# Weights of the last two layers fetched in 256 KB pieces, one per expert tile, and prepared four slots later

### What does this kernel compute?

```python
x = x + L0_attn(layernorm(x))     # 16 heads, 8 key/value heads, rope, softmax
x = x + L0_ffn(layernorm(x))      # 8 experts, the best 2 of each token, plus a shared one
x = x + L1_attn(layernorm(x))     # linear attention: needs W_in, W_out, their biases
x = x + L1_ffn(layernorm(x))      # ternary weights:

gamma = mean(abs(w))              # over the whole matrix, so all of w must have been read
wq = clip(round(w / (gamma + 1e-8)), -1, 1)
y = (sigmoid(x @ w1q.T) * (x @ w2q.T)) @ w3q.T
```

### Which lines change?

The five loads of the weights no longer start together in slot 3. The rope table and the biases go first. Then `w_b` comes in four pieces of 512 columns (256 KB) in slots 3 to 6, `tern12` in six pieces in slots 7 to 12, `tern3` in three pieces in slots 13 to 15. A load that is split counts on the same semaphore as before, which is waited for at 16 per piece. The copies of biases and `w_b` keep their slots. The absolute sums on ACT move from slots 12 to 15 to slots 16 to 19, those on DVE from 14 and 15 to 17 and 18, the thresholds and ternary weights three slots later, the PE matmul of the sums from slot 16 to slot 20. Nothing else is touched.

```diff
@@ ACT, prep()
-                act.dma_start(wb_raw[:, :], w_b).then_inc(c_in["b1"], 16)
-                act.dma_start(t12[:, :], tern12).then_inc(c_in["b2"], 16)
-                act.dma_start(t3[:, :], tern3).then_inc(c_in["b3"], 16)
                 act.dma_start(cs1[:, :], rope1).then_inc(c_in["b4"], 16)
                 act.dma_start(br_f[:, :], brows).then_inc(c_in["b4"], 16)
-                yield
-                for _ in range(4):
-                    yield
+
+                for i in range(4):
+                    c = slice(i * 512, (i + 1) * 512)
+                    act.dma_start(wb_raw[:, c], w_b[:, c]).then_inc(c_in["b1"], 16)
+                    yield
+                pieces = iter(range(2 * TW // 512))
+
+                def load_t12():
+                    i = next(pieces)
+                    c = slice(i * 512, (i + 1) * 512)
+                    act.dma_start(t12[:, c], tern12[:, c]).then_inc(c_in["b2"], 16)
+
+                load_t12()
+                yield
                 act.wait_ge(c_in["b4"], 32)
                 ops.activation(br_h[:, :], br_f[:, 0:4 * D], ACT.Copy).then_inc(setup_r, 1)
                 ops.activation(sel_r[:, :], br_f[:, 4 * D:4 * D + P], ACT.Copy).then_inc(setup_r, 1)
-                act.wait_ge(c_in["b1"], 16)
+                act.wait_ge(c_in["b1"], 64)
                 for i in range(4):
+                    load_t12()
                     c = slice(i * 512, (i + 1) * 512)
                     ops.activation(wb_hi[:, c], wb_raw[:, c], ACT.Copy).then_inc(q_hi, 1)
                     yield
-                act.wait_ge(c_in["b2"], 16)
+                load_t12()
+                yield
+                for i in range(3):
+                    c = slice(i * 512, (i + 1) * 512)
+                    act.dma_start(t3[:, c], tern3[:, c]).then_inc(c_in["b3"], 16)
+                    yield
+                act.wait_ge(c_in["b2"], 96)
                 for j in range(2):
@@ DVE, prep()
-                dve.wait_ge(c_in["b3"], 16)
+                for _ in range(3):
+                    yield
+                dve.wait_ge(c_in["b3"], 48)
@@ PE, prep()
-                for _ in range(13):
+                for _ in range(17):
                     yield
                 pe.wait_ge(q_abs, 6)
```

### What does the profiler show before the change?

One profiled execution on the slowest core, in us unless ns is written; L12 is line 12 of the kernel. 1 busy time (PEld: TensorE's weight loads), 2 busy tenths in 40 slices (PEclk: granted clock), 3 DMA queues, 4 the chain that ended last, 5 costly groups with the idle time before them and its releaser, 6 DMA issues.

```text
span 681.4 us, 10447 instructions
## 1 busy us (share of the span) xinstructions
PE 531.3 (78%) x3558; PEld 428.2 (63%) x3558; DVE 404.9 (59%) x981; ACT 292.4 (43%) x617; POOL 281.8 (41%) x417
## 2 busy tenths in 40 slices
PE   3365978889888888887775397999906899999976
PEld 2243545656556564756465387989804788888875
DVE  2353364767677585756344364796515788888643
ACT  2404436373636455462511035755502455455432
POOL 3706152462627264540304323343157776654300
PEclk9657778999999899998996687999957999999988
DMA  8600000010100001010100075444351111110000
GB/s 292 246 0 17 1 2 32 1 62 2 48 17 24 25 13 37 1 48 2 47 15 17 21 247 163 113 110 112 98 191 46 35 51 40 38 31 14 16 16 31
DMA packets 31347, 39.56 MB, mean 58 GB/s; under 512 B 9632, under 2 KB 27552, under 8 KB 30400
## 3 DMA queue, kind: packets, MB, share of 16 engines
q1 hardware_dynamic: 26016, 25.31, 11.0%
q0 software_dynamic: 4432, 9.33, 5.3%
q10 hardware_dynamic: 848, 4.26, 1.6%
HBM read 27.25 MB, written 11.51 MB: 57 GB/s over the span
## 4 chain that ended last, share of the span: by engine, by line
PE 57%; DVE 16%; ACT 11%; DMA 5%; POOL 4%; issue 4%; ACTq 1%; SPq 0%; DVEq 0%; POOLq 0%
PE bank_c L1371 5%; DVE nmx L944 4%; PE bank_s L1271 4%; ACT pT L727 4%; PE bank_p L1271 3%; PE bank_c L1353 3%; PE bank_s L1402 3%; PE bank_c L1275 3%; PE bank_c L1276 3%; PE bank_c L1277 3%; PE bank_g L1275 2%; PE bank_c L1652 2%; PE bank_g L1276 2%; PE bank_g L1277 2%; PE bank_c L1653 2%
## 5 line engine op out<-in xcount | busy, mean ns | idle before, releaser
L727 ACT ACTIVATE pT<-bank_s 128x512 f32<-128x512 f32 x128 | 69.5, 595 | 41.5 <-PE bank_s L1402 40.7
L944 DVE TENSOR_REDUCE nmx<-bank_c 128x2 f32<-128x512 f32 x80 | 55.1, 689 | 46.7 <-PE bank_c L1371 40.3
L493 POOL TENSOR_TENSOR rt<-raw,rope_sb 128x384 f32<-128x384 f32 x16 | 16.1, 1004 | 122.6 <-ACT raw L666 109.3
L594 POOL DMA_INDIRECT xt<-h_rows,tb_x x39 | 37.7, 967 | 65.9 <-DMA tb_x<-row_ids 39.1
L1371 PE MATMUL bank_c<-kT,qT 64*128 64x256 f32 x160 | 44.4, 361 | 25.4 <-DVE nmx L944 20.7
L1371 PEld LDWEIGHTS bank_c<-kT,qT 64*128 64x128 f32 x160 | 26.6, 208 | 51.3 <-DVE nmx L944 36.1
L1402 PE MATMUL bank_s<-qT,kT 64*128 64x512 f32 x128 | 38.3, 525 | 9.9 <-ACT pT L727 5.5
L885 DVE TENSOR_TENSOR mh_lo<-bank_s,mh_hi 128x512 fp32r<-128x512 f32 (+1 forms) x42 | 27.3, 651 | 28.8 <-ACT mh_hi L656 20.3
L603 POOL DMA_INDIRECT yg<-y_rows,row x32 | 31.9, 998 | 23.3 <-DMA y_rows<-yt 14.7
L1353 PE MATMUL bank_c<-pT,vv 128*32 128x256 f32 x512 | 38.2, 420 | 1.3 <-ACT pT L727 1.2
L578 POOL DMA_INDIRECT row_ids<-tok,pos x32 | 32.0, 1000 | 9.2 <-issue 8.6
(11 more groups left out here) (303 smaller groups left out, 1769.0 us busy)
## 6 DMA issues: line engine op xcount, KB each, us to landing
y_rows<-yt SPq DMA_DIRECT2D x39, 128.0 KB
we_raw<-in_w_e SPq DMA_DIRECT2D x4, 1216.0 KB, 13.5
xL<-in_x SPq DMA_DIRECT2D x8, 256.0 KB, 2.8
xW<-in_x SPq DMA_DIRECT2D x8, 256.0 KB
h_rows<-hB SPq DMA_DIRECT2D x8, 256.0 KB
x_mid<-xW SPq DMA_DIRECT2D x8, 256.0 KB, 2.1
xB<-x_mid SPq DMA_DIRECT2D x8, 256.0 KB
out_y<-xB SPq DMA_DIRECT2D x8, 256.0 KB, 2.1
```

Source lines behind the costliest of these rows:

```text
L594: ops.indirect_dma_start(xt[i % 4][:, :], None, h_d[:, :], bass.IndirectOffsetOnAxis(ap=tb_x[:, i:i + 1], axis=0)).then_inc(m_in[i % 4], 16)
L727: ops.activation(probs(a, h, tc), bS[h], ACT.Exp).then_inc(a_exp, 1)
L944: ops.tensor_reduce(dst, first_bank(u).rearrange("p (st n) -> p st n", st=NT), AX.X, ALU.max, negate=True).then_inc(a_max, 1)
```

### How fast was the old version?

| | before |
|---|---|
| median of three runs | 677.25 us |
| profiled execution | 683.19 us |
| its span, first to last instruction | 681.4 us |
| mean granted TensorE clock | 0.894 of full speed |
| PE / DVE / ACT / POOL busy | 78% / 59% / 43% / 41% |
| DMA, bytes moved | 39.56 MB |

### What did the forecast say?

A 512-byte row-number transfer among the burst of weights was taken to bound this stretch of phase M; 7.3 + 1.0 - 1.9 - 0.3 = 6.1 us off 677.25 gave 671.2 us, range 667.0 to 676.3.

### Faster or slower?

New time over old: 0.9938, so faster.

The changed kernel took 674.52 us, the median of 20 runs, against 678.09 for the kernel before in 20 runs beside it. The ratio is 0.9938, 95% interval 0.9916 to 0.9960: faster by 4.2 us (2.7 to 5.7). One of the changed kernel's 20 runs, the profiled one with 680.99 us, counts as slow and is left out of the ratio; the medians alone stand 3.6 us apart. Forecast were 671.2 us and a gain of 6.1.

What follows compares the result with a forecast made beforehand.

Steps and rivals of the forecast that it cites:

- the signs named for being right: Slot 9: no row wait; numbers 2-3.5 us; clock 1.00; slot 10: `mh_lo` wait 1-1.5 us; slot 11 about 6 us sooner.
- The burst goes: Slots 9 and 10 lose their wait for rows and the slow clock behind it: gain 7.3 us.
- the bias copies lose their cover: Bias copies in slots 8 and 9, no longer hidden by PE's standstill, make PE wait: loss 1.9 us.
- Rival 1: Uncovered work hides after all, ACT's lateness absorbed or slots 9 to 11 short as plain: 669.0 us; chance 0.26.
- Slot 3 issues three loads: Two fewer load issues on ACT shrink PE's wait for `mh_lo` in slot 5: gain 1.0 us.
- The traffic of the pieces costs nothing, covered by 2.46 us of room: Delay to row numbers and gathers while pieces are in flight stays within the spare 2.46 us: cost nothing.
- the issues: Ten more load issues on ACT, one per slot, cost 0.1 each in slots 9 to 11: loss 0.3 us.
- The bound of 1.7 us: A piece adds at most 0.83 us to each of two transfers, numbers and gather: 1.7 together.
- rival 3: Row numbers stay late in slots 3 to 15, costing a quarter of the lateness per slot: 684.7 us; chance 0.05.
- Later sums, thresholds and ternary weights: Same instructions and slot lengths three or four slots further on, ternary slots ending in slot 29: cost nothing.
- Rival 2: Pieces queue one behind the other, DVE waits for `tern3` in slot 17 some 5 us: 676.2 us; chance 0.07.
- Rival 4: Late numbers had another cause or pieces delay them as much; only slot 5 improves, by 1.0: 676.2 us; chance 0.08.

Runs made afterwards that it cites:

- e0: The changed kernel itself, timed once more beside the kernel before: ratio 0.9927, phase M 87.59 us.
- e1: The changed kernel with the row numbers of 12 tiles instead of 8 fetched ahead: ratio 0.9885 to the kernel before, phase M 84.67 us.
- e4: The kernel before, five whole loads still in slot 3, with rope table and biases issued ahead of the weights: ratio 1.0038, phase M 95.55 us.
- e2: The kernel before, all loads at once and biases last, with row numbers of 12 tiles instead of 8 fetched ahead: ratio 0.9986, phase M 90.23 us.
- e8: The changed kernel with the row numbers of 7 tiles instead of 8 fetched ahead: ratio 1.0163 to the kernel before, phase M 101.37 us.
- e5: The kernel before with rope table and biases issued first and row numbers of 12 tiles instead of 8 fetched ahead: ratio 0.9941, phase M 86.32 us.

### Why was the prediction right, and where its sum was off?

The sign and the place were right, and the gain of 6.1 came out as 4.2. The time lay in the range, whose lower end, 669.0 - 1.7, should read 667.3. Of the signs named for being right, two came: the granted clock was 1.00 over the whole of phase M, and slot 11 began 6.0 us sooner, counted from slot 4 (17.98 for 23.97). Three did not: PE waited 1.14 us for rows in slot 9, row numbers took up to 4.4 us, and slot 10 had no wait for `mh_lo`. So the steps held, with one exception and some luck:

- *The burst goes, and the bias copies lose their cover*: 7.3 - 1.9 = 5.4 put down for slots 9 and 10, and 11.56 - 6.14 = 5.4 found. That the two agree is luck, for the parts differ, and the second profile (e0) gives 6.1. Of the 1.9 us that remain over two plain slots in the first profile, 1.14 is a wait for rows, and ACT's copies fell into it:

```profile
408.87 1.05 ACT L806 ACTIVATE br_h<-br_f 128x1024 fp32r<-128x1024 f32 x1
...
410.01 0.62 ACT L812 ACTIVATE wb_hi<-wb_raw 128x512 fp32r<-128x512 f32 x1
410.65 0.60 ACT L656 ACTIVATE mh_hi<-bank_s 128x512 fp32r<-128x512 f32 x1
```

  `mh_hi` begins when PE has transposed the late rows (410.17 + 0.44), which is also when the copies end (410.01 + 0.62). So each covered the other, and the prediction did not have that wait. Where nothing covers the copies, e1 shows their price with the first quarters of `w_b`: 1.5 us over slots 9 to 11, against 1.9 + 0.3. Rival 1, that they hide, fell with that. (Put down for `wb_hi` was 0.52, start to start; its row has 0.61.)
- *Slot 3 issues three loads*: 1.0 put down, slot 5 went from 3.51 to 2.49, 1.0.
- *The traffic of the pieces costs nothing, covered by 2.46 us of room*: **this term was wrong, and in the first profile it is the whole difference.** Slots 4 and 6 to 8 together lengthened from 8.90 to 9.35, and slots 11 to 19 from 20.58 to 22.48 us: 2.35 lost, for 0.3 put down for the issues. The 2.05 between them takes the 6.1 to the 4.2 found, but for 0.1. Slots 11 to 19, then slots 20 to 40, in the kernel before and after:

```profile
422.26:442.84 20.58, 20.22 (x148) 19.43 (x147) 16.56 (x38) 15.04 (x37) 7.62 (x9) 1.00 0.39 107
442.84:490.06 47.22, 46.66 (x329) 43.63 (x328) 36.32 (x80) 26.36 (x62) 16.78 (x17) 1.00 0.41 107
```

```profile
414.76:437.24 22.48, 20.02 (x144) 19.20 (x145) 15.50 (x33) 14.72 (x35) 9.50 (x10) 1.00 0.66 184
437.24:484.39 47.15, 46.68 (x330) 43.80 (x329) 37.47 (x85) 27.06 (x65) 16.18 (x17) 1.00 0.40 107
```

  The second profile splits the same 4.2 us otherwise: 6.1 gained in slots 9 and 10 and 1.0 in slot 5, 0.55 lost in slots 4 and 6 to 8, 1.5 in slots 11 to 19 and 0.85 from slot 20 on. One profile places a term to within about 1 us. The bound of 1.7 us took one piece's duration for each of two transfers. Gathers alone, the ten of 39 whose landing the profile shows, from issue to landing:

```profile
DMA to landing us min/median/max: 2.7/3.5/5.8
```

  Numbers 4.26 for 1.98 and gathers up to 5.25 for 2.77 are 4.8 us more, beyond the room. (Not all of the gathers' part need be the pieces': in e4 a gather took 4.5 us at 430.38, 20 us after the last weights had landed.) The loads of slot 3 are 960 KB, biases among them, not one piece; and the 2.46 us was taken from one tile in calm traffic. e1 shows how much hangs on the numbers: with the room widened by four slots, phase M is 2.9 us shorter than in e0. Of that, 1.3 lie in slots 11 to 19, which are then 0.2 longer than before (20.74), and 1.5 from slot 20 on, where no weights are in flight (46.53 us, and 46.55 in e2). So part of it has nothing to do with the change. e8 shows the edge from the other side. The pricing rule put down for rival 3 was a quarter of each microsecond beyond the room, per slot: (4.8 - 2.46) / 4 = 0.6 per slot at the worst latencies. Slots 11 to 19 lost 0.21 each. That rival, at a chance of 0.05, was the right mechanism, at a price that didn't turn the sign.
- *Later sums, thresholds and ternary weights*: nothing put down, and 47.15 us after (48.07 in e0) against 47.22 before from slot 20 to slot 41. DVE had no wait for `tern3`, ACT none for `w_b` or `tern12`. (The 2.1 to 2.5 us put down for every slot from 11 on did not hold even in the kernel before: slot 20 took 2.88 there, slot 27 2.66.)

Rival 2, the pieces one behind the other, fell: pieces landed in 3.2 to 4.9 us while one was issued every 2.5 on average. The rule of the Trainium skill behind it ("DMA: Bandwidth & Descriptors", section Bandwidth: batch to 1 MiB or more, measured there on loads issued from GpSimd) did not decide here, where ACT issues the loads. Whole loads were no better than pieces where the numbers were early (0.9891 against 0.9885) and worse where they weren't (0.9986 against 0.9927).

Rival 4, another cause for the late numbers or pieces that delay them as much, fell with the result: tile 9's numbers took 4.26 us instead of 8.94, and slots 9 and 10 lost 5.4. What the prediction did not see at all is that biases and numbers were both late behind one standstill. With early numbers and an undivided burst, biases last gave 0.9986 (e2), biases first 0.9941 (e5). Pieces with the biases last were not run, so what the order is worth in the change itself isn't shown.

### What carries over to other kernels?

A tiny transfer on which a chain hangs is priced by what else is in flight, not by its bytes; count the slots between its issue and its use, and fetch it further ahead before reshaping the bulk loads. Four more tiles of row numbers ahead took 2.9 us more off phase M, on top of the 4.2 of the change, and made the size of the loads immaterial. When a standstill goes, list everything that was late or done behind it, as the next one ends it.

### What did the runs show of the hardware?

- 512 bytes of row numbers landed in 1.98 us in quiet, 4.26 among 256 KB pieces with rows of 2 KB, and up to 12.5 beside whole loads with rows of 6 to 12 KB, though they were on another queue than the weights. Beside whole loads they landed about when the load did: in e4, issued at 396.86 and 404.18, at 409.4 and 410.6, with `tern3` at 409.4.
- Not gathers and numbers alone: a store of 128 KB, 1.7 us in quiet, took 10.3 beside the burst and held ACT for 1.74 us in e5.
- The clock did not fall each time PE waited: after 2.07 us of idleness in e5 the slot stayed at 1.00; with 1.76 us in e2 the slot of the wait showed 0.95 and the next one 0.57. What decides between the two isn't settled here.
- Executions of one kernel spread over 10 us or more (670.61 to 680.99 for the changed one). Of the 7.1 us between the spans of its two profiles, 4.1 lie ahead of slot 4, 3.0 behind slot 41 and 0.03 between.
